# One load queue, an attention with its score products pulled ahead, and plain fp32 products in the first MLP and the second attention

## The chip, the cores and the metric

The kernel runs on one Trainium2 chip, on 8 cores. The batch holds 8 sequences of 256 tokens with 256 features, and each core computes one whole sequence; the weights are given to each core, and no core talks to another. The time is the device time of the slowest of the 8 cores, in microseconds (us). Each core has five engines that run side by side and wait for each other on semaphores: TensorE (PE, products into the 8 banks of PSUM), VectorE (DVE), ScalarE (ACT), GpSimd (POOL, which can't read PSUM) and SyncE (SP, which issues transfers).

## The reference, cut to what matters

```python
def reference(x, ...):
    x = x + attn_a(layernorm(x), ...)   # attention of 16 heads, one shared key/value head, causal; then an MLP
    x = x + ffn(layernorm(x), ...)      # gated, 8-bit weights
    x = x + attn_b(layernorm(x), ...)   # attention of one head
    x = x + ffn(layernorm(x), ...)      # the same weights again

def attn_a(x, ...):
    h = ln(x, ln1_g, ln1_b)
    q, (k, v) = h @ wq + bq, split(h @ wkv + bkv)        # 16 queries of 16, one k and one v of 16
    probs = softmax(causal(q @ k.T * 16 ** -0.5))
    x = (probs @ v) @ wo + bo + x
    return gelu(ln(x, ln2_g, ln2_b) @ wfc + bfc) @ wproj + bproj + x     # wfc 256x1024, wproj 1024x256

def attn_b(x, w_qkv, b_qkv, w_out, b_out):
    q, k, v = split(x @ w_qkv.T + b_qkv)
    return softmax(q @ k.T / 16) @ v @ w_out.T + b_out

def ffn(x, ...):      # gate and up 256x768, down 768x256, all rounded to float8_e4m3fn, with a scale a column
    return ((silu(x @ gate_w * gate_scale) * (x @ up_w * up_scale)) @ down_w) * down_scale
```

All of it is in fp32.

## The kernel before

The program of each engine is written out by hand, in order, with `wait_ge` on semaphores; nothing is scheduled. 256 tokens are two halves (`HALVES`) of 128, and 256 features two tiles (`KT`) of 128. In order of time:

1. **Start.** `x_in` is loaded in two halves. DVE takes the statistics, POOL the power -0.5 (`power`), DVE makes `hn`, PE turns it (`turn`, `turn_apart`), ACT and DVE apply the first affine into `in_full`. The products with `wkv_raw` and `wq_raw` are plain fp32. POOL makes `y` (the input normalised once) and the bases `base1` and `base2` that are added later.
2. **First attention.** Each score block is computed twice. `scores(s)` with the queries on the partitions gives DVE the row maxima (`maxima`, tiles `m`); PE turns these (`turn_maxima`), they are written under the queries in `mid_lo` (the program's `qst`), and `shifted(t)` then gives the scores with keys on the partitions and the maximum already subtracted. ACT takes `exps`, POOL clears the later keys of the diagonal blocks (`clear_later_keys`), and `values(t, b)` multiplies with v and with a column of ones. DVE divides (`normalise`), PE turns the heads, and `head_output` multiplies with `wo_raw`.
3. **First MLP.** The products are made of three fp32r products: each factor is split into a high part (rounded to fp32r) and a low part (the rest), and hi·hi, hi·lo and lo·hi are added in PSUM. ACT rounds `wfc` in four pieces (`round_fc`), and POOL subtracts them (`wfc_low`). The low part of `wproj` is made by ACT (`round_proj`, `negate_proj`) and by a transfer on POOL's queue that adds the raw weight to the negated high part (`proj_low`).
4. **8-bit weights.** Gate, up and down are rounded to 8 bits: DVE adds a grid (`lifted`, `lift_on`), a transfer on POOL's queue takes it off (`drop_grid`), ACT or DVE finish (`undo`).
5. **Gated FFN**, twice (`gated(3, ..)` and `gated(5, ..)`): six tiles, a gate and an up product each of two fp32r products a tile and k, then `down` with the high and the low part of the fused activation (`fhi`, `flo`).
6. **Second attention.** The weights are folded beforehand: `wqk` are the turned query and key weights, their product is `mqk`, and `wvb`·`wout` is `wvo`. The tensors `shift`, `z_hi`, `z_lo` and `bvo` carry the biases. All products on the activations are again of three fp32r products. The tiles g, vw, pb and mqk lie in the memory of `wfc_hi` and `wfc_lo`, so the profile shows them under these names.

The transfers stand on two hardware queues: SP issues x, wkv, wq, wo, wfc, wqkb, wproj, gate, up, down, wvb, wout; ACT issues `columns` (biases and scales by feature, 18.5 KB) and `rows` (four rows, copied to all 128 partitions, 512 KB). POOL's own order at the second layer norm decides when `rstd` comes:

```python
            pool.tensor_tensor(base2[:, :, :], base2[:, :, :], base1[:, :, :], ALU.add).then_inc(E("base2"), 1)
            wfc_low(2)
            wfc_low(3)
            ...
            variance_power(2, 0)
            drop_grid("gate", 0)
            proj_low(0)
            variance_power(2, 1)
```

`wfc_low(c)` waits for `round_fc(c)`, which on ACT stands behind the last exponentials, a table load for the gelu and the copies of `wqk`.

## Time and profile before

| what | value |
|---|---|
| median of 3 runs | 120.17 us (118.94 to 120.68) |
| the profiled execution | 118.9 us |
| its spans on the 8 cores | 111.9 to 117.2 us |
| PE busy | 92.7 us, 79% |
| DVE, ACT, POOL busy | 70.4, 57.3, 34.4 us |

The profile is of core 6, the slowest of that execution, if nothing else is said. Its span of 117.2 us is from the first to the last instruction; the execution's own time is 1.7 us more. Busy times of a PE row overlap: a product's duration is from its issue to its last write, while the next product starts earlier, so the rate of a stream of products is read from the starts. A plain fp32 product of 128x256 shows as two instructions in the trace, an fp32r product as one.

### The profile page before, as it was taken

How to read it: one execution, taken by the hardware profiler on the slowest of the kernel's cores; microseconds unless marked ns; L12 is line 12 of the kernel's file. 1: busy time of each engine (PE TensorE's matmuls, PEld its weight loads, DVE VectorE, ACT ScalarE, POOL GpSimd, SP SyncE). 2: the span in 40 equal slices, each digit the busy share in tenths (PEclk: the TensorE clock that was granted, in tenths of full speed). 3: DMA queues.
4: the chain of work that ended last, by engine and by line, in shares of the span. 5: the costliest groups of instructions: out<-in, count | busy, mean ns of one | idle time of the engine just before them, and what ended most of it. 6: DMA issues, size and time to landing. Idle time of an engine off the chain costs nothing.

```text
span 117.2 us, 1726 instructions; the slowest of 8 cores (111.9 to 117.2 us)
## 1 busy us (share of the span) xinstructions
PE 92.7 (79%) x637; PEld 74.3 (63%) x637; DVE 70.4 (60%) x176; ACT 57.3 (49%) x117; POOL 34.4 (29%) x53
## 2 busy tenths in 40 slices
PE   6809999798799605996996399579999597959980
PEld 2204587565466404785995399279998496629980
DVE  6432268653857306543899962635878745874862
ACT  4304454766261933604779882515763227426810
POOL 6519903465500072543072242000005500120000
PEclk9995899999999995599999959976999999999999
DMA  3989899995000000509506995000000000000002
GB/s 79 151 195 295 224 300 313 313 298 185 6 0 6 3 0 0 134 1 188 124 6 93 244 244 134 0 0 0 0 6 0 3 0 0 0 0 6 3 0 90
DMA packets 7065, 10.67 MB, mean 91 GB/s; under 512 B 784, under 2 KB 5136, under 8 KB 7056
## 3 DMA queue, kind: packets, MB, share of 16 engines
q1 hardware_dynamic: 4848, 6.60, 18.4%
q0 software_dynamic: 1920, 3.41, 14.1%
q10 hardware_dynamic: 288, 0.54, 3.1%
q8 instruction: 5, 0.08, 0.3%
q14 instruction: 4, 0.03, 0.1%
HBM read 7.93 MB, written 0.26 MB: 70 GB/s over the span
## 4 chain that ended last, share of the span: by engine, by line
PE 57%; DVE 14%; DMA 11%; ACT 9%; issue 4%; POOL 3%; SPq 0%; DVEq 0%
PE bank L788 41%; DMA wproj_lo<-in_wproj 6%; DMA x_in<-in_x 5%; PE bank L868 3%; PE bank L879 3%; POOL wfc_lo L241 2%; DVE hn L614 2%; PE bank L799 2%; ACT mid_lo L345 2%; DVE bnst L608 1%; DVE y L723 1%; PE bank L804 1%; PE bank L794 1%; PE bank L859 1%; PE bank L854 1%
## 5 line engine op out<-in xcount | busy, mean ns | idle before, releaser
L220 POOL TENSOR_TENSOR rstd<-mv,neg_half 128x1 f32<-128x1 f32 x8 | 5.1, 640 | 29.6 <-DVE mv L610 29.6
L551 DVE TENSOR_REDUCE m<-bank 128x2 f32<-128x512 f32 (+1 forms) x12 | 8.2, 689 | 4.4 <-PE bank L854 4.2
L794 PE MATMUL bank<-zeros_b 128*128 128x512 bf16 x25 | 9.2, 511 | 1.0 <-DVE zeros_b L493 1.0
L799 PE MATMUL bank<-ident,hn 128*128 128x128 f32 x10 | 2.3, 316 | 9.2 <-DVE hn L614 5.9
L351 ACT ACTIVATE probs<-bank 128x512 f32<-128x512 f32 x12 | 6.8, 597 | 5.5 <-PE bank L868 5.4
L241 POOL TENSOR_TENSOR wfc_lo<-wfc_raw,wfc_hi 128x512 fp32r<-128x512 f32 x4 | 5.0, 1267 | 13.8 <-ACT wfc_hi L341 13.8
L711 DVE SCALAR_TENSOR_TENSOR probs<-bank,columns,probs 128x256 f32<-128x256 f32 x12 | 5.8, 484 | 5.4 <-ACT probs L457 3.3
L457 ACT ACTIVATE probs<-bank,columns 128x256 f32<-128x256 f32 x12 | 5.7, 474 | 6.5 <-PE bank L788 6.3
L799 PEld LDWEIGHTS bank<-ident,hn 128*128 128x128 f32 x10 | 1.3, 153 | 10.9 <-DVE hn L614 6.6
L788 PE MATMUL bank<-in_hi,wfc_hi 128*128 128x256 f32 x24 | 6.2, 287 | 1.9 <-issue 1.0
L788 PE MATMUL bank<-wproj_hi,mid_hi 128*128 128x256 f32 x16 | 5.0, 329 | 2.8 <-DMA wproj_lo<-in_wproj 2.8
L788 PE MATMUL bank<-in_hi,gate_8bit 128*128 128x256 f32 x24 | 5.4, 310 | 2.1 <-DVE wfc_lo L703 1.5
L614 DVE TENSOR_SCALAR hn<-bank,mv,rstd 128x256 f32<-128x256 f32 x4 | 2.2, 542 | 7.6 <-POOL rstd L220 7.6
L374 ACT ACTIVATE in_hi<-bank,columns 128x128 fp32r<-128x128 f32 x4 | 1.7, 456 | 9.5 <-PE bank L804 5.6
L868 PE MATMUL bank<-mid_lo,kst 128*128 128x256 f32 x24 | 5.1, 313 | 1.3 <-ACT mid_lo L345 1.3
L788 PEld LDWEIGHTS bank<-in_hi,wfc_hi 128*128 128x128 f32 x24 | 4.5, 188 | 2.3 <-issue 2.3
L788 PE MATMUL bank<-in_hi,wfc_lo 128*128 128x256 f32 x24 | 5.8, 281 | 0.0
L788 PEld LDWEIGHTS bank<-in_hi,gate_8bit 128*128 128x128 f32 x24 | 4.1, 212 | 2.5 <-DVE wfc_lo L703 1.7
L788 PEld LDWEIGHTS bank<-wproj_hi,mid_hi 128*128 128x128 f32 x16 | 3.7, 232 | 3.0 <-DMA wproj_lo<-in_wproj 3.0
L788 PE MATMUL bank<-wo_raw,ao 128*128 128x256 f32 x16 | 5.5, 481 | 0.0
L788 PE MATMUL bank<-in_lo,gate_8bit 128*128 128x256 f32 x24 | 5.4, 312 | 0.0
L794 PEld LDWEIGHTS bank<-zeros_b 128*128 128x128 bf16 x25 | 2.8, 120 | 4.1 <-issue 2.2
(230 smaller groups left out, 292.8 us busy)
## 6 DMA issues: line engine op xcount, KB each, us to landing
wfc_raw<-in_wfc SPq DMA_DIRECT2D x1, 1024.0 KB, 13.2
wproj_raw<-in_wproj SPq DMA_DIRECT2D x1, 1024.0 KB, 16.0
wproj_lo<-in_wproj POOLq DMA_DIRECT2D x2, 512.0 KB, 7.0
gate_raw<-in_gate_w SPq DMA_DIRECT2D x1, 768.0 KB, 15.6
up_raw<-in_up_w SPq DMA_DIRECT2D x1, 768.0 KB, 16.8
down_raw<-in_down_w SPq DMA_DIRECT2D x1, 768.0 KB, 13.9
gate_raw<-gate_lift POOLq DMA_DIRECT2D x2, 384.0 KB, 4.2
up_raw<-up_lift POOLq DMA_DIRECT2D x2, 384.0 KB, 6.5
```

What stands on the lines that cost most here:

```text
L220: pool.tensor_tensor(dst, src, neg_half[:, 0:dst.shape[1]], ALU.pow).then_inc(E(ok), 1)
L241: pool.tensor_tensor(chunk(w["wfc"][1], c, 4), chunk(raw["wfc"], c, 4), chunk(w["wfc"][0], c, 4).bitcast(F32), ALU.subtract).then_inc(E("w ...
L351: act.activation(probs[t], banks[ST[t % 3]][:, :], ACT.Exp, scale=HD ** -0.5)\
L457: act.activation(silu[:, t, :], banks[pairs[t % 3][0]][:, 0:S], ACT.Silu, scale=col["gate_scale"][:, t:t + 1]).then_inc(E("silu"), 1)
L551: dve.reduce_max(dst, src, axis=AX_X).then_inc(E("max"), 1)
L614: dve.tensor_scalar(hn[:, i, :], src, mv[:, i, 0:1], rstd[:, i:i + 1], ALU.subtract, ALU.mult)\
L711: dve.scalar_tensor_tensor(out=full[:, t, :], in0=banks[pairs[t % 3][1]][:, 0:S], scalar=col["up_scale"][:, t:t + 1], in1=silu[:, t, :], o ...
L788: ins = pe.matmul(o, sta, mov, start=(first and n == 0), stop=(last and n == len(products) - 1))
L794: pe.matmul(banks[b][:, :], zeros_b[:, :], zeros_b[:, :].unsqueeze(1).broadcast_to([P, 4, P]), start=True, stop=True)
L799: ins = pe.transpose(banks[b][:, c0 + P * k:c0 + P * k + P], src[:, tile(k)], ident[:, :])
L868: ins = pe.matmul(o[:, :, odd, :], kst[:, odd, tokens(kh)], qst[:, 2 * s:2 * s + 2, tokens(i)], start=(odd == 0 or not masked), stop=not m ...
L879: ins = pe.matmul(banks[b][32 * j:32 * j + 32, tile(s)], vaug[:, kh, :], probs[t][:, tile(j)], start=(kh == 0), stop=(i == 0 or kh == 1))
```

## The change

It does five things.

- SP issues every load, in this order: x, columns, wkv, wq, wfc, rows, wo, gate, wqkb, up, wproj, down, wvb, wout. ACT issues none.
- In the first attention the score products stand further ahead of the maxima's transposes, the maxima of the second half are turned two pairs at a time, and part of them is written by DVE; `y` is made by DVE; the second query tile's product stands behind the selection of the keys; ACT makes `ao` of the first half.
- Both products of the first MLP are plain fp32 from `raw["wfc"]` and `raw["wproj"]`. `round_fc`, `wfc_low`, `round_proj`, `negate_proj`, `proj_low`, `middle` and the low parts of the second layer norm's output go.
- All products of the second attention are plain fp32, and the splits go. The query's constant is one column (`query_constant`, 128x1) that is added to the negated maximum by a small DVE instruction, where it was a 128x256 product. The products for `z` move from ahead of the first MLP to behind the first FFN, those for `bvo` from there to ahead of the first FFN.
- In both FFNs the last of the six tiles of `down` is one plain fp32 product in place of a high and a low one. `undo` of up's second half goes from ACT to DVE.

```diff
-            for name, src in (("wkv", wkv), ("wq", wq), ("wo", wo), ("wfc", wfc), ("wqkb", w_qk_t), ("wproj", wproj),
-                              ("gate", gate_w), ("up", up_w), ("down", down_w), ("wvb", w_v), ("wout", w_out_t)):
+            load("columns", col_table[:, :], columns)
+            for name, src in (("wkv", wkv), ("wq", wq), ("wfc", wfc)):
+                load(name, raw[name][:, :, :], tiles(src))
+            load("rows", row_table[:, :], rows.partition_broadcast(P))
+            for name, src in (("wo", wo), ("gate", gate_w), ("wqkb", w_qk_t), ("up", up_w), ("wproj", wproj),
+                              ("down", down_w), ("wvb", w_v), ("wout", w_out_t)):
...
-            wfc_low(2)
-            wfc_low(3)
...
             variance_power(2, 0)
-            drop_grid("gate", 0)
-            proj_low(0)
             variance_power(2, 1)
-            drop_grid("gate", 1)
-            proj_low(1)
-            drop_grid("up", 0)
-            drop_grid("up", 1)
-            drop_grid("down", 0)
+            for name in ("gate", "up", "down"):
+                for c in range(2):
+                    drop_grid(name, c)
             variance_power(3, 0)
-            drop_grid("down", 1)
             variance_power(3, 1)
...
-            def fc_tile(c, part, weights, first, last):
-                return accumulate([(banks[FC[c]][:, S * j:S * j + S], wp[:, k, tile(2 * c + j)], part[:, k, :])
-                                   for k in range(KT) for j in range(2) for wp in weights], first=first, last=last)
...
             for c in range(FC_CHUNKS):
...
+                accumulate([(banks[FC[c]][:, S * j:S * j + S], raw["wfc"][:, k, tile(2 * c + j)], in_full[:, k, :])
+                            for k in range(KT) for j in range(2)]).then_inc(E("fc"), 1)
...
+                pe.wait_ge(E("gelu"), c + 1)
+                return accumulate([(banks[PROJ[j]][:, 0:H], full[:, t, tokens(j)], raw["wproj"][:, t, :])
+                                   for t in (2 * c, 2 * c + 1)], first=False, last=(c == FC_CHUNKS - 1))
...
+            def query_constant(i):
+
+                o = banks[(3, 0)[i]][:, S:S + 1]
+                accumulate([(o, in_full[:, k, tokens(i)], shift[:, KT + k:KT + k + 1]) for k in range(KT)]
+                           + [(o, ident[:, :], shift[:, 2 * KT:])]).then_inc(E("cq"), 1)
```

Three places show the new order. First SP's queue, the loads up to the attention's (in the rows, `in_` names the tensor in memory). Before:

```order
L182 DMA x_in<-in_x 128x256 x2
L182 DMA wkv_raw<-in_wkv 128x2x48
L182 DMA wq_raw<-in_wq 128x2x256
L182 DMA wo_raw<-in_wo 128x2x256
L182 DMA wfc_raw<-in_wfc 128x2x1024
```

After:

```order
L181 DMA x_in<-in_x 128x256 x2
L181 DMA columns<-in_columns 128x37
L181 DMA wkv_raw<-in_wkv 128x2x48
L181 DMA wq_raw<-in_wq 128x2x256
L181 DMA wfc_raw<-in_wfc 128x2x1024
L181 DMA rows<-in_rows 128x1024
L181 DMA wo_raw<-in_wo 128x2x256
```

The two loads that ACT issued at its start now stand third and seventh on SP.

Second PE in the middle of the first attention. `kst,mid_lo` with `mask_b,ident_b` is one `scores`, `ident,m0` and `ident,m1` are turned maxima, `mid_lo,kst` is one `shifted`, `probs,vaug` are `values`. Before:

```order
L859 MATMUL bank5<-ident,m0 128x128 x4
L852 MATMUL bank4<-kst,mid_lo 128x512
L854 MATMUL bank4<-mask_b,ident_b 128x2x128
L868 MATMUL bank0<-mid_lo,kst 128x2x128 x2
L852 MATMUL bank6<-kst,mid_lo 128x512
L854 MATMUL bank6<-mask_b,ident_b 128x2x128
L868 MATMUL bank1<-mid_lo,kst 128x2x128 x2
L859 MATMUL bank5<-ident,m0 128x128 x4
L852 MATMUL bank3<-kst,mid_lo 128x512
L854 MATMUL bank3<-mask_b,ident_b 128x2x128
L868 MATMUL bank2<-mid_lo,kst 128x2x128 x2
```

After:

```order
L791 MATMUL bank5<-ident,m0 128x128 x4
L784 MATMUL bank4<-kst,mid_lo 128x512
L786 MATMUL bank4<-mask_b,ident_b 128x2x128
L784 MATMUL bank6<-kst,mid_lo 128x512
L786 MATMUL bank6<-mask_b,ident_b 128x2x128
L799 MATMUL bank0<-mid_lo,kst 128x2x128 x2
L799 MATMUL bank1<-mid_lo,kst 128x2x128 x2
L791 MATMUL bank5<-ident,m0 128x128 x4
L784 MATMUL bank3<-kst,mid_lo 128x512
L786 MATMUL bank3<-mask_b,ident_b 128x2x128
L784 MATMUL bank4<-kst,mid_lo 128x512
L786 MATMUL bank4<-mask_b,ident_b 128x2x128
```

A second `scores` now stands between each turn of the maxima and the `shifted` that waits for it.

Third POOL around the second layer norm; `rstd<-mv,neg_half` is the power. Before:

```order
L258 TENSOR_TENSOR base2<-base2,base1 128x512
L241 TENSOR_TENSOR wfc_lo<-wfc_raw,wfc_hi 128x512 x2
L220 TENSOR_TENSOR rstd<-mv,neg_half 128x1
L269 DMA gate_raw<-gate_lift0 128x768
L276 DMA wproj_lo<-in_wproj 128x4x256
L220 TENSOR_TENSOR rstd<-mv,neg_half 128x1
```

After:

```order
L240 AFFINE_SELECT probs<-probs 128x512 x6
L251 TENSOR_TENSOR base2<-base2,base1 128x512
L223 TENSOR_TENSOR rstd<-mv,neg_half 128x1 x2
L260 DMA gate_raw<-gate_lift0 128x768
L260 DMA gate_raw<-gate_lift1 128x768
```

Nothing stands between `base2` and the powers any more, and the transfers stand behind both.

## Rows read from the trace of the kernel before

**Rows 1.** The page: busy time of PE; granted clock in 40 slices.

```profile
PE 92.7 (79%) x637; PEld 74.3 (63%) x637; DVE 70.4 (60%) x176; ACT 57.3 (49%) x117; POOL 34.4 (29%) x53
...
PEclk9995899999999995599999959976999999999999
```

**Rows 2.** The chain that ended last, in order of time: start us, us, what.

```profile
1.22 6.14 DMA x_in<-in_x
...
41.60 2.48 POOL wfc_lo L241 x2
44.08 0.53 POOL rstd L220
...
59.31 6.93 DMA wproj_lo<-in_wproj
```

**Rows 3.** Issues of transfers: queue, count, size, us from issue to landing.

```profile
rows<-in_rows ACTq DMA_DIRECT2D x1, 512.0 KB, 7.0
...
wq_raw<-in_wq SPq DMA_DIRECT2D x1, 256.0 KB, 9.0
...
wkv_raw<-in_wkv SPq DMA_DIRECT2D x1, 48.0 KB, 7.8
```

**Rows 4.** Windows of core 6, PE: stretch, length, busy (instructions), granted clock, DMA.

```profile
11.04:12.81 1.77, 1.77 (x5) 0.55 0.97 259
16.96:38.00 21.04, 18.91 (x187) 1.00 0.51 165
38.00:55.43 17.43, 11.04 (x58) 0.80 0.28 51
45.24:50.25 5.01, 5.01 (x13) 0.51 0.32 78
...
55.43:61.19 5.76, 5.76 (x48) 1.00 0.33 76
61.19:71.46 10.27, 7.44 (x51) 0.83 0.84 174
71.46:73.19 1.73, 1.73 (x11) 1.00 0.72 178
71.46:76.89 5.43, 3.41 (x18) 1.00 0.23 57
84.20:87.02 2.82, 2.82 (x26) 1.00 0.02 6
87.02:90.49 3.47, 3.47 (x19) 1.00 0.00 0
92.62:100.71 8.09, 7.25 (x60) 1.00 0.00 0
```

**Rows 5.** Window of core 0, PE, the products with wkv.

```profile
8.45:9.42 0.97, 0.97 (x5) 1.00 1.13 358
```

**Rows 6.** Timeline of PE, core 6: start, us, instruction, [idle before, releaser].

```profile
21.18 0.47 PE L868 MATMUL bank<-mid_lo,kst 128*128 128x256 f32 x2 [0.41 <-ACT mid_lo L345]
...
23.54 0.51 PE L868 MATMUL bank<-mid_lo,kst 128*128 128x256 f32 x2 [0.50 <-ACT mid_lo L345]
...
31.04 0.44 PE L859 MATMUL bank<-ident,m 128*128 128x128 f32 x2 [0.81 <-DVE m L551]
...
45.24 0.69 PE L799 MATMUL bank<-ident,hn 128*128 128x128 f32 x2 [5.27 <-DVE hn L614]
...
51.83 1.84 PE L788 MATMUL bank<-columns,wqk 128*128 128x1 f32 x16
...
53.98 0.41 PE L804 MATMUL bank<-ident,hn 128*128 128x128 f32 x2
...
66.28 0.38 PE L788 MATMUL bank<-wproj_hi,mid_hi 128*128 128x256 f32 x1 [2.83 <-DMA wproj_lo<-in_wproj]
```

**Rows 7.** Groups by line: count | busy us, mean ns | idle before, releaser.

```profile
L551 DVE TENSOR_REDUCE m<-bank 128x2 f32<-128x512 f32 (+1 forms) x12 | 8.2, 689 | 4.4 <-PE bank L854 4.2
...
L588 DVE TENSOR_TENSOR gate_raw<-gate_raw,gate_lift 128x768 f32<-128x768 f32 x2 | 1.9, 947 | 0.0
...
L593 DVE TENSOR_SCALAR down_8bit<-down_raw 128x768 fp32r<-128x768 f32 x2 | 1.1, 552 | 0.0
```

More of the change, by code:

```diff
@@ L78, in build @@
         raw = {n: sb(f"{n}_raw", s) for n, s in (shapes | shapes8).items()}
-        w = {n: [sb(f"{n}_{part}", shapes[n], F32R) for part in ("hi", "lo")] for n in ("wfc", "wproj")}
-        g_hi, vw_hi, pb_hi, mqk_hi = (w["wfc"][0][:, :, S * n:S * n + S] for n in range(4))
-        g_lo, vw_lo, pb_lo, mqk_lo = (w["wfc"][1][:, :, S * n:S * n + S] for n in range(4))
-        mqk = [mqk_hi, mqk_lo]
-        wvo = [sb(f"wvo_{part}", [P, KT, H], F32R) for part in ("hi", "lo")]
+        g, vw, mqk, wvo = (raw["wfc"][:, :, S * n:S * n + S] for n in range(4))
         w8 = {n: sb(f"{n}_8bit", s, F32R) for n, s in shapes8.items()}
@@ L325, in _, with query @@
                 .then_inc(E("k_hi"), 1)
-            act.activation(v_t[VT, :], banks[3][VT, 0:S], ACT.Identity, bias=col["bkv"][VT, :]).then_inc(E("v_t"), 1)
-            for k in range(KT):
+            def query(k):
                 act.wait_ge(E("q"), k + 1)
@@ L698, in _ @@
             norm(3, 1, proj_out[1])
[L699 removed]
             split_second(3, 7, 5)
[L702 to L704 removed]
+            undo("up", 1)
             def gated(n, pairs):
@@ L959, in _ @@
             values(7, 3).then_inc(E("pv"), 1)
+            pe.wait_ge(E("m_dve"), 3)
             pe.wait_ge(E("exp"), 8)
             shifted(10)
-            pe.wait_ge(E("attn"), 1)
-            turn(5, attn[:, 0, :]).then_inc(E("ts"), 1)
+            pe.wait_ge(E("raw"), 1)
+            for j in range(4):
+                ins = pe.transpose(banks[4][:, tile(j)], att_raw[0][:, tile(j)], ident[:, :])
+            ins.then_inc(E("ta"), 1)
             pe.wait_ge(E("exp"), 9)
             shifted(11, masked=True)
-            values(8, 7)
             pe.wait_ge(E("raw"), 2)
@@ L1008, in _ @@
+            head_output(0, 0, 1).then_inc(E("wo"), 1)
+            pe.wait_ge(E("ao1"), 1)
+            head_output(1, 4, 0, last=False)
+            pe.wait_ge(E("ao1"), 2)
+            head_output(1, 4, 1).then_inc(E("wo"), 1)
+            pe.wait_ge(E("base2"), 1)
+            residual(0, PROJ[0], base2)
+            for k in range(KT):
+                head_output(0, PROJ[0], k, last=False)
+            turn_weights(1, 6)
             pe.wait_ge(E("hn_0"), 2)
             turn(7, hn[:, 0, :]).then_inc(E("T_0"), 1)
-            pe.wait_ge(E("ao"), 2)
@@ new lines, in _ @@
+            pe.wait_ge(E("in4_11"), 1)
+            pe.wait_ge(E("scaled"), 2)
+            for r in range(KT):
+                accumulate([(banks[(5, 6)[r]][:, 0:S], mqk[:, k, tile(r)], in_full[:, k, :]) for k in range(KT)])\
+                    .then_inc(E("g"), 1)
+            query_constant(1)
+            for k in range(KT):
+                pe.wait_ge(E(("g_act", "g_dve")[k]), 1)
+                for i in range(HALVES):
+                    ins = pe.matmul(banks[(3, 0)[i]][:, 0:S], g[:, k, tokens(i)], in_full[:, k, :],
+                                    start=(k == 0), stop=(k == 1))
+                    if k == 1:
+                        ins.then_inc(E("sb"), 1)
@@ new lines, in _, with values_out @@
+            pe.wait_ge(E("wvo_kept"), 1)
+            def values_out(i):
+                accumulate([(banks[(1, 7)[i]][:, 0:H], in_full[:, k, tokens(i)], wvo[:, k, :]) for k in range(KT)])\
+                    .then_inc(E("vw"), 1)
+            values_out(0)
+            pe.wait_ge(E("pb"), 1)
+            turn(4, pb[:, 0, :]).then_inc(E("pt"), 1)
+            values_out(1)
+            pe.wait_ge(E("pb"), 2)
+            turn(2, pb[:, 1, :]).then_inc(E("pt"), 1)
+            pe.wait_ge(E("vw_act"), 1)
```

541 lines of the change are left out of this document (210 added, 331 removed).

## The prediction, made before the changed kernel was run

> **What bounds the kernel now.** I read the page first: PE is busy for 79% of the span, and its clock falls in some slices, to the lower level (1.2 GHz, 0.5 of the full 2.4) for stretches at 44 to 50 us and near 67 us [rows 1]. So neither "PE-bound" nor "latency-bound" holds for the whole. The chain in order of time says where the end is set by something else [rows 2]: the input's second half lands at 7.36 us, POOL's two subtractions for `wfc` and the power behind them stand ahead of the second layer norm, and the transfer for `wproj_lo` holds the MLP. The timeline gives what PE lost there: 5.27 us before 45.24, 2.83 us before 66.28, and in the attention short waits of 0.41, 0.50 and 0.81 us for turned maxima and their copies [rows 6]. The windows then give each stage its length and its clock [rows 4]. I cost the change by stage, on core 6.
>
> **The price of a product.** Eight instructions, four plain fp32 products of 128x256, take 1.73 us, 0.43 us each; 48 fp32r products of the first MLP take 5.76 us, 0.12 each, so a set of three costs 0.36 [rows 4]. Plain fp32 costs 0.07 us more per product and saves every split.
>
> **Start.** The two loads on ACT's queue run beside x; `rows` has 512 KB, issued at 1.2 us, and takes 7.0 us [rows 3], and x's second half lands at 7.36 [rows 2]. On core 0, PE starts its first products at 8.45 and not 11.04 [rows 4, 5]: a core whose x is early. With `rows` behind wfc I expect x early on all cores and the first product at 8.3 on the slowest, 2.7 us earlier; bounds are 7.6 (x right behind its first half) and 11.0 (no gain). PE is then idle for less time, so the four wkv instructions take 0.97 us [rows 5] and not 1.77 at a clock of 0.55 [rows 4], 0.8 less. The moved second query product and the stack behind it on DVE cost 0.2. DVE's two `y` instructions stand in its wait for `k_hi`. `wkv` and `wq` took 7.8 and 9.0 us to land [rows 3]; they are ahead of the large loads and must land by 8.3 and 9.3. **-3.3 us.**
>
> A rule speaks against one queue. By the Trainium skill, DMA: Bandwidth & Descriptors, section Issuing engines are not separate DMA queues, all transfers run on the same 16 engines and several issuers only save issue time; by that alone the merged queue gives nothing and costs the two issues that ACT did. The same page, section Queues, rings and completion order, lets each engine alternate between queues packet by packet, and by that x shared its engines with `rows` and no longer does. The trace bears out the second: the two cores differ in when x lands, and `rows` is in flight all that time.
>
> **First attention.** From the first score product to the last values product PE needs 21.04 us, 18.91 of it busy; 2.13 is idle [rows 4], among it the waits above [rows 6]. In the new order a second `scores` stands behind each turn of the maxima, so the wait has cover of about 0.4 us; the last maxima's copy no longer waits behind a copy of `att_raw`. Two products with wo (0.87 us) leave this stretch for the next. Taking all idle out gives -3.0. Walking the new order with the durations of the rows (maxima 0.69 us on DVE [rows 7]) I come to 17.1 us, -4.0. I take **-3.5**. Bounds are -0.9 (only the products move) and -5.0. DVE has now 12 maxima and three copies in this order; its 8.2 us [rows 7] leave room.
>
> **Second layer norm.** This stretch has 17.43 us [rows 4]. POOL's power no longer waits for ACT's rounding: 5.27 idle goes [rows 6]. With it goes the cause of the lower clock: 5.01 us of PE work run at 0.51 [rows 4], at the full level they take half, -2.5. The 20 tiny products for `z` (51.83 to 53.98, 2.15 us [rows 6]) leave. The affine of the second half is shared by ACT and DVE and has no low part: -0.35. The two products with wo come in, +0.87. What is late next is DVE's chain of statistics, power and norm, under the base2 products; it costs nothing as long as these 1.3 us stand there. **-9.4**, bounds -8 and -10.
>
> **First MLP.** Before: 5.76 and 10.27 us [rows 4], with 2.83 of waiting [rows 6] and a clock of 0.83. After: 32 plain products at 0.43, 13.8 us, without a wait if the gelu (one pair per 1.73 us of PE) keeps up and wproj has landed long before. **-2.2.** Cores that waited less gain less; those start from a shorter span.
>
> **To the first gate product.** 5.43 us now [rows 4]. `mqk` and its turn stay on the path; the DVE step for `mqk`'s low part is replaced by `undo` of up, 0.55 us [rows 7]. The products for `bvo` take the place of warming products. **-0.1.** The grid's addition takes 0.95 us on DVE for half a weight [rows 7], the two steps ahead of it about as much; all of it but one pair of these steps now stands under the MLP, some 10.3 us of its first 11.2, and is done about 1 us before the first half's statistics come.
>
> **FFNs.** The last tile of `down` is one product of 0.43 where two of 0.12 stood, and it is the fifth tile's low part that comes before it; half 0's end is +0.35 us in each FFN, against `down`'s 2.82 us for 24 products [rows 4]. **+0.7.**
>
> **Second attention.** Under its layer norm PE did 3.47 us [rows 4]; it now does `z` and `wvo`, 3.9: +0.4. The query constant's six tiny products come between the two turns. From the first g product to the first `out`: 8.09 us now, at full clock [rows 4]. After: g 4 products and constant (2.4), scores 4 (1.7), maximum and its small addition (0.6), exponential (0.5), the second half's turn, values products and copies under it, `out` 2 (0.9), with latencies 7.9: -0.1 or so. **+0.3**, bounds -1 and +1.5; the new 128x1 addition has no row of its own and I put it between 0.15 and 0.3 us.
>
> **Sum.** 118.9 - 3.3 - 3.5 - 9.4 - 2.2 - 0.1 + 0.7 + 0.3 = **101.4 us**. The profiled execution is 1% under the median of 120.17; I keep the sum as it stands, since the start on the slowest core is what varies between executions.
>
> **Rivals.** (1) *The start doesn't gain.* x lands late because all cores load at once, not because of `rows`, or wq lands no earlier than 11.2. Then -3.3 becomes about -0.5: 104.2. For it: the loads' landing times are far above their size, on a queue that is always full. Against: core 0. 15%. It is also where the Trainium skill's section on issuing engines would end. (2) *The attention keeps its length.* The chain maxima, turn, copy, shifted, exponential is as long as before and PE merely waits elsewhere, now behind a DVE that also copies. Only the 0.87 us leave: 104.0. 12%. (3) *The grid work is late.* The grid transfers start later than before, under the MLP, and the first FFN waits for up's second half: each transfer more than 3 us late costs as much; about 103.5. 5%. (4) *Slower.* Plain fp32 work alone brings PE's clock to the lower level, as it is at 45.24 to 50.25, where the same instructions run at 0.51 [rows 4]. Some 58 plain products from the first MLP to the end of the second attention cost 0.43 more each, 25 us: 126. It decides above 46 products at the low level, which eat the gain and 2% more. Against: the eight instructions at 71.46 are plain fp32 and run at 1.00 [rows 4], and the fall at 45 follows 5 us of idleness. 3%. The forecast itself: 65%.
>
> **How the numbers follow.** The likeliest is 101.4. Its own bounds and the first three rivals, alone, give 98.5 to 105.5. A difference of 2% is about what a measurement of this kernel can tell from none. Faster by more: 0.96; within 2%: 0.02; slower: 0.02.
>
> **What would show it.** The first wkv product near 8 us on all cores; the last values product about 17.5 us after the first score product; idle before the second layer norm's first turn under 1 us and a granted clock near 1.00 from there to the MLP's end; the MLP's two stages at 13.8 us without a wait; first gate product near 58. I am wrong if the attention's chain or the loads still set the pace, or if the clock stays low in dense plain fp32.

## The result, and the profile after

The changed kernel takes **111.28 us** (median; 111.00 to 111.33), the kernel before 119.90 in the same comparison (118.94 to 120.68): ratio 0.927, 95% interval 0.910 to 0.943. It is faster, as forecast, but the gain is 8.6 us where 17.5 were forecast, and 111.28 lies outside 98.5 to 105.5. The profiled execution took 111.26, with a span of 109.3 on core 5, the slowest; the other cores span 102.2 to 106.2. Before, the cores were 111.9 to 117.2. A ratio with an interval is taken from fast executions alone (those in which neither half of the chip, cores 0 to 3 and 4 to 7, ran over 1% longer than the other at a lower clock); a median is of all executions of a kernel.

The page of the changed kernel, core 5 (busy time; granted clock in 40 slices, against [rows 1]):

```profile
PE 96.7 (88%) x579; PEld 75.4 (69%) x579; DVE 61.2 (56%) x156; ACT 47.3 (43%) x99; POOL 24.4 (22%) x45
...
PEclk9999999999999999999999759997555579999999
```

PE is busier than before, 96.7 us against 92.7, though it executes fewer instructions: part of the time was not taken away, it was turned into slow work. The two low stretches of [rows 1] at 44 to 50 and near 67 us are gone. Two others stand in the line: near 61 to 65, in the first FFN, where core 6 before had a short one too (76 to 80 us in [rows 1]), and from 74 to 89 us, in the second attention, where the kernel before had the full clock.

Windows of core 5 (stretch, length, busy (instructions), granted clock, DMA share, GB/s), the answer to [rows 4]:

```profile
8.81:10.58 1.77, 1.77 (x5) 1.00 0.93 259
15.31:34.20 18.89, 18.56 (x187) 1.00 0.71 227
34.20:41.79 7.59, 6.90 (x39) 1.00 0.00 0
41.79:55.68 13.89, 13.89 (x65) 1.00 0.70 172
55.68:61.39 5.71, 3.41 (x17) 1.00 0.00 0
...
61.39:71.89 10.50, 10.50 (x72) 0.84 0.00 0
71.89:80.02 8.13, 7.08 (x40) 0.71 0.00 0
80.02:92.42 12.40, 12.05 (x39) 0.64 0.01 1
```

The stages where waits were removed are as forecast: the second layer norm stretch has 7.6 us (17.43 before, [rows 4]) and the MLP 13.9 without a wait. The last two rows are the miss: the second attention's layer norm takes 8.13 us at a clock of 0.71 (5.60 before, 87.02 to 92.62), and the stretch from the first g product to DVE's first use of `out` 12.40 at 0.64 (8.09 before at 1.00).

PE in the second attention, core 5 and then core 4, the fastest core (start, length, line, operation; in brackets idle before):

```profile
71.89 1.84 PE L717 MATMUL bank<-columns,wqk 128*128 128x1 f32 x16
...
74.04 2.55 PE L717 MATMUL bank<-wout_raw,wvb_raw 128*128 128x256 f32 x8
...
77.65 0.98 PE L717 MATMUL bank<-shift,in_full 128*128 128x1 f32 x4 [0.63 <-ACT in_full L428]
...
80.02 3.75 PE L717 MATMUL bank<-in_full,wfc_raw 128*128 128x256 f32 x8 [0.43 <-ACT in_full L430]
...
84.70 3.76 PE L1081 MATMUL bank<-in_full,wfc_raw 128*128 128x256 f32 x8
```

```profile
70.78 1.97 PE L717 MATMUL bank<-wout_raw,wvb_raw 128*128 128x256 f32 x8
...
75.31 3.32 PE L717 MATMUL bank<-in_full,wfc_raw 128*128 128x256 f32 x8 [0.43 <-ACT in_full L430]
...
79.37 1.97 PE L1081 MATMUL bank<-in_full,wfc_raw 128*128 128x256 f32 x8
```

Eight plain instructions take 1.97 us at 2.4 GHz (core 4, wvo and scores) and 3.75 at 1.2 GHz. Core 5 fell behind the twenty one-column products for z and did not recover for 14 us; core 4 fell only at g and was back for the scores. Every core has such a stretch, each of its own length: from the end of the first FFN to the first use of `out` the eight cores take 16.7 to 20.5 us. Cores 1, 3 and 6 take 20.5 us there like core 5. Against core 4, 7.1 us shorter in all, core 5 loses 3.8 there, 1.7 at the start and 1.5 in the first FFN.

### The profile page after: what moved, and what is told of

Same layout as the page of the kernel before. It is cut to its first block, busy times and chain, and to the rows that moved or that the text cites. A ratio compares the mean times of both kernels' runs of the same rounds, so it can differ in the third digit from the quotient of the medians.

```text
span 109.3 us, 1559 instructions; the slowest of 8 cores (102.2 to 109.3 us)
## 1 busy us (share of the span) xinstructions
PE 96.7 (88%) x579; PEld 75.4 (69%) x579; DVE 61.2 (56%) x156; ACT 47.3 (43%) x99; POOL 24.4 (22%) x45
## 4 chain that ended last, share of the span: by engine, by line
PE 76%; DVE 10%; ACT 4%; DMA 4%; issue 3%; SPq 0%; DVEq 0%
PE bank L717 45%; PE bank L1021 4%; DMA x_in<-in_x 4%; PE bank L799 3%; PE bank L1081 3%; PE bank L810 3%; PE bank L912 2%; PE bank L728 2%; PE bank L791 2%; PE bank L733 2%; PE bank L786 2%; PE bank L780 1%; PE bank L909 1%; PE bank L784 1%; PE bank L1027 1%
## 5 line engine op out<-in xcount | busy, mean ns | idle before, releaser
L717 PE MATMUL bank<-in_full,wfc_raw 128*128 128x256 f32 x40 | 10.9, 435 | 1.0 <-ACT in_full L354 0.6
L717 PEld LDWEIGHTS bank<-in_full,wfc_raw 128*128 128x128 f32 x40 | 8.5, 218 | 2.9 <-issue 0.8
L415 ACT ACTIVATE probs<-bank,columns 128x256 f32<-128x256 f32 x12 | 5.7, 475 | 6.4 <-PE bank L717 6.3
L717 PE MATMUL bank<-wproj_raw,probs 128*128 128x256 f32 x32 | 7.1, 379 | 0.0
L717 PEld LDWEIGHTS bank<-wproj_raw,probs 128*128 128x128 f32 x32 | 6.1, 190 | 0.8
L240 POOL TENSOR_SCALAR_AFFINE_SELECT probs<-probs 128x512 f32<-128x512 f32 x6 | 3.8, 636 | 8.0 <-ACT probs L329 8.0
L368 ACT ACTIVATE probs<-bank,columns 128x256 f32<-128x256 f32 x8 | 3.4, 472 | 4.8 <-PE bank L717 4.8
L717 PE MATMUL bank<-in_lo,up_8bit 128*128 128x256 f32 x24 | 5.3, 304 | 0.0
L717 PE MATMUL bank<-in_hi,up_8bit 128*128 128x256 f32 x24 | 5.2, 303 | 0.0
L1021 PE MATMUL bank<-down_8bit,mid_lo 128*128 128x256 f32 x20 | 5.0, 298 | 0.0
L1021 PE MATMUL bank<-down_8bit,mid_hi 128*128 128x256 f32 x20 | 4.3, 280 | 0.0
## 6 DMA issues: line engine op xcount, KB each, us to landing
down_raw<-in_down_w SPq DMA_DIRECT2D x1, 768.0 KB, 20.5
```

The source lines that it names most:

```text
L240: pool.affine_select(out=p, in_=p, compare_op=ALU.is_ge, fill=0.0, base=0, pattern=[[0, 4], [1, P]], channel_multiplier=-1).then_inc(E("cl ...
L368: ins = act.activation(full[:, t, :], banks[FC[c]][:, S * j:S * j + S], ACT.Gelu_apprx_tanh, bias=col["bfc"][:, t:t + 1])
L415: act.activation(silu[:, t, :], banks[pairs[t % 3][0]][:, 0:S], ACT.Silu, scale=col["gate_scale"][:, t:t + 1]).then_inc(E("silu"), 1)
L717: ins = pe.matmul(o, sta, mov, start=(first and n == 0), stop=(last and n == len(products) - 1))
L1021: pe.matmul(banks[DOWN[j]][:, 0:H], src[:, t, tokens(j)], w8["down"][:, t, :], start=(t == 0 and ok == "fhi"), stop=False)
```

## The experiments

All ratios are against the kernel before on the same chip; four runs shared a chip each. The changed kernel itself was run twice more: 109.3 us in the second batch (before 120.04) and 110.75 in the last (before 120.19; ratio 0.918, 0.910 to 0.927).

### Batch 1: what brings the clock down, and the start

**z_in_mlp.** In place of the loop for z behind the FFN, z in three pieces, into bank 4:

```diff
             for c in range(FC_CHUNKS):
+                if c > 0:
+                    shift_products(c - 1)
                 accumulate([(banks[FC[c]][:, S * j:S * j + S], raw["wfc"][:, k, tile(2 * c + j)], in_full[:, k, :])
```

> The changed kernel, but the twenty one-column products for z stand in three pieces between the four fc chunks of the first MLP (their copy to shift behind the last gelu), not ahead of the wvo products. In the changed kernel cores 1, 3, 5 and 6 show the lower clock from the wvo products on (8 instructions in 2.55 to 2.76 us), the others only from the g products on. Theory Z (these small products bring the clock down on those cores): all cores keep the full clock through wvo (1.97 us) and fall at the g products like cores 0, 2, 4 and 7 do; the MLP is 2.2 us longer, the stretch from FFN to first g product 1 to 1.5 us shorter, since the norm's chain then ends last, and the slowest core gains 2 to 3 us at the full clock: 109 to 110.5 us. Theory W (the waits bring it down, and there is now a wait of 1.2 us more ahead of the first turn): the clock is low from wvo or the turn on, 112 to 113 us. Theory P (plain fp32 work in the second attention lowers the clock, whatever stands ahead): low in the g products on all cores, 111 to 112.5 us.

Measured: 109.47 us (108.10 to 111.27; before 118.75). In the profile, its fastest execution, five of eight cores stay at the full clock throughout, with spans of 101.3 to 101.7; the others have 103.3 to 106.2. No core falls ahead of the first g product, where four do in the changed kernel's profile, and two run g at the lower clock, where all eight do. The waits are still there and one is longer. Core 0, at the full clock:

```profile
73.53 0.44 PE L728 MATMUL bank<-ident,hn 128*128 128x128 f32 x2 [1.21 <-DVE hn L595]
74.53 0.58 PE L717 MATMUL bank<-shift,in_full 128*128 128x1 f32 x4 [0.56 <-ACT in_full L428]
...
76.04 1.97 PE L717 MATMUL bank<-in_full,wfc_raw 128*128 128x256 f32 x8 [0.43 <-ACT in_full L430]
```

Z holds in part: without the small products a fall is rarer, and it still occurs; in the other five executions the slowest core spans 107.2 to 109.3 us.

**warm_waits.** Products of `zeros_b` in the two waits:

```diff
             turn(4, hn[:, 0, :]).then_inc(E("T_0"), 1)
...
+            warm(0, 3)
             pe.wait_ge(E("shift"), 1)
...
             turn_apart(2, 1, hn[:, 1, :]).then_inc(E("T_1"), 1)
+            warm(0, 2)
             pe.wait_ge(E("in4_10"), 1)
```

> The changed kernel with 3 products of zeros_b (128x512, bf16) between the first half's turn and the query constant, and 2 between the second half's turn and the g products, where PE waits 0.83 and 0.43 us for copies. Theory W (these waits bring the clock down): cores 0, 2, 4 and 7 run the g and score products at the full clock (8 instructions in 1.9 us, not 3.3 to 3.8) and become 2 to 3 us shorter; cores 1, 3, 5 and 6, which fall earlier, recover sooner or stay. Slowest core 108.5 to 111. Theory Z (the small z products alone): no core changes, 111.3. Theory P (plain fp32 itself): no core changes, 111.3 to 111.8.

Measured: **106.60 us** (106.18 to 108.62), below every expectation. The small z products are still there, and core 5 of this kernel still falls behind them; but it is back by the query constant:

```profile
72.16 3.26 PE L717 MATMUL bank<-wout_raw,wvb_raw 128*128 128x256 f32 x8
...
75.63 1.05 PE L723 MATMUL bank<-zeros_b 128*128 128x512 bf16 x3
...
77.98 1.97 PE L717 MATMUL bank<-in_full,wfc_raw 128*128 128x256 f32 x8
...
80.36 1.97 PE L1083 MATMUL bank<-in_full,wfc_raw 128*128 128x256 f32 x8
```

wvo is slow (3.26 us), g and scores are not. In the profile five of the eight cores fall ahead of the query constant, and all eight run g and the scores at the full clock (8.37 us from the first g product to the first use of `out`): five dense products in waits of 0.83 and 0.43 us do what 14 us of PE's own work did not do on core 5 above. P is refuted: the same plain fp32 products run at the full clock.

**z_and_warm.** Both edits, and 5 more zeros_b products behind wvo.

> Both edits together, and 5 more products of zeros_b behind wvo, where PE would wait for the second layer norm's first half. If what stands ahead of the second attention sets its clock (Z and W together), all cores have the granted clock near 1.00 from the FFN to the second FFN, the first g to first out takes 7.2 us and not 12.4 on the slowest core, the stretch ahead of it about 5.7 and not 8.1, and the MLP is 2.2 longer: 105 to 106.5 us. If plain fp32 products lower the clock by themselves (P), the g and score products stay at half clock and it takes 110 to 113 us.

Measured: 106.02 us (105.83 to 106.52), ratio 0.900 (0.894 to 0.905). The clock is near 1.00 in the second attention on all cores. Its price is the 2.2 us of z in the MLP, of which 1.1 come back in the second attention's layer norm, so it gains little over warm_waits. Seven of the eight cores fall in the first FFN in its profile (10.4 to 10.5 us, 8.95 on the core that doesn't), where two did in z_in_mlp with the same products on PE.

**loads_before.** The loads as they were; SP has the old order of the weights again, and ACT issues two:

```diff
...
+            act.dma_start(col_table[:, :], columns).then_inc(E("loaded_columns"), 16)
+            act.dma_start(row_table[:, :], rows.partition_broadcast(P)).then_inc(E("loaded_rows"), 16)
```

> The changed kernel with the loads as before: columns and rows issued by ACT, the weights in the old order on the other queue. Theory Q (rows beside x delays the second half of x): the first wkv product stands near 11 us on the slowest core and between 8.5 and 11 on the others, not at 8.81 and 7.5 to 8.4; 113 to 114 us, or 2 us over the changed kernel. Rival (the start does not gain from the order of loads): 111 to 111.6 us, with the same first product.

Measured: 114.94 us, ratio 0.977 (0.965 to 0.988), and the first product at 8.6 to 11.3 us. Q holds, and the loss is larger than its own 3 us (the changed kernel has ratios of 0.918 and 0.927). Part of it stands elsewhere: the MLP takes 14.1 to 15.1 us on its eight cores, not 13.9, at a third clock value that the last section shows; that the loads bring it is not shown. PE on core 4 there:

```profile
8.61 0.66 PE L726 MATMUL bank<-ident,hn 128*128 128x128 f32 x2 [3.59 <-DVE hn L475]
...
10.79 1.91 PE L715 MATMUL bank<-in_full,wkv_raw 128*48 128x256 f32 x4 [0.24 <-DVE in_full L479]
```

The later x is, the longer PE idles ahead of it, and the products that follow run at half rate (1.91 us, 1.03 on core 0 of [rows 5]).

### Batch 2: what keeps the clock down, and a fast version

**after_again.** The changed kernel.

> The changed kernel itself, unedited, beside the other runs of this batch. It was measured at 111.3 us on another chip; the kernels of the batch before this were set against the kernel before alone. Expected 110.5 to 111.5 us here, with a lower clock in the second attention on every core.

Measured: 109.30 us (107.81 to 109.69).

**scores_fp32r.** It leaves out the splits, so its sums are not the kernel's:

```diff
-                accumulate([(banks[(5, 6)[r]][:, 0:S], mqk[:, k, tile(r)], in_full[:, k, :]) for k in range(KT)])\
+                accumulate([(banks[(5, 6)[r]][:, 0:S], mqk[:, k, tile(r)], in_hi[:, k, :])
+                            for k in range(KT) for _ in range(3)])\
```

and the same for the scores, with g, mqk and the input in fp32r tiles.

> The changed kernel with the g and score products of the second attention (16 plain fp32 instructions of 256 columns, two of them a product) written as three fp32r products each of the same operands, so 24 and no split: the sums there are three times too large, and the splitting is left out; it is a kernel for the time alone. Waits and small products stay. Theory P (a plain fp32 stretch holds the lower clock once it has fallen, fp32r does not): the clock is back within 3 to 4 us of the first g product, as in the first FFN, g to first out is 8 to 9 us on the slowest core and not 11.3; 108 to 109.5 us. Theory W (only what stands ahead and between decides): the low stretch stays as long, and since three fp32r products take 0.36 us for 0.43 at the full clock and 0.64 for 0.87 to 0.94 at the lower one, 1.5 us are saved at most: 109.5 to 110.5 us.

Measured: 110.00 us (109.16 to 110.42), ratio 0.922 (0.902 to 0.943): not faster than the changed kernel. g and scores on core 4:

```profile
78.98 2.90 PE L718 MATMUL bank<-in_hi,mqk_r 128*128 128x256 f32 x12 [0.43 <-ACT in_hi L431]
...
82.81 2.91 PE L1084 MATMUL bank<-in_hi,g_r 128*128 128x256 f32 x12
```

Twelve fp32r instructions take 2.9 us in both places, 0.24 each, twice the 0.12 of [rows 4]: the clock stays low through them as it does through plain ones. On cores 0 and 7 the full clock lasts to the first g product and falls in this row of fp32r products. So g and the scores need not be plain fp32 for the clock to fall there or to stay low.

**constant_ahead.** `query_constant(1)` ahead of the g loop, one line moved.

> The changed kernel with the second half's query constant (six one-column products) ahead of the g products, not between them and the score products, so that 16 plain fp32 products of 256 columns stand in a row behind it. Theory S (one-column products among the dense ones hold the clock down): recovery comes within the row, and the score products run at the full clock (1.97 us for 8, not 3.76) on cores 1, 3, 5, 6 too; 108.5 to 110 us. Theory P (plain fp32 at the lower clock does not bring it back): as the changed kernel, 111 us, since the constant's 0.7 us only changes its place. The score products then wait for g's copies 0.3 us more.

Measured: 109.35 us, as after_again. On core 6 the row of g is slow and the scores are not:

```profile
79.96 3.76 PE L717 MATMUL bank<-in_full,wfc_raw 128*128 128x256 f32 x8
83.52 2.01 PE L1081 MATMUL bank<-in_full,wfc_raw 128*128 128x256 f32 x8
```

So S has the row it wanted: within an unbroken stretch the clock comes back, in 3.6 us. The two cores that had fallen ahead of it take 19.2 us for the second attention, where such cores take 20.5 in the changed kernel; but the constant adds 0.7 us ahead of g at the full clock and 1.3 at half rate, and the median shows no gain. Whether one-column products between dense ones delay the return is not decided by it.

**best1.** Made for speed: five dense products as in warm_waits, `warm(0, 14)` for `warm(0, 10)` at the start, 2 and 3 around the third layer norm's second turn, and on DVE:

```diff
             query_low(0)
-            query_low(1)
             stack(0, 0)
+            query_low(1)
...
             stats(3, 1, proj_out[1])
-            split_low(3, 0)
+            undo("up", 1)
             norm(3, 1, proj_out[1])
+            split_low(3, 0)
             split_second(3, 7, 5)
-            undo("up", 1)
```

> A version made for speed: the changed kernel with the 3 and 2 zeros_b products in the second attention's waits, 14 instead of 10 of them at the start, 2 and 3 around the second turn of the third layer norm; DVE's first stack copy ahead of the second query's low part; and DVE's undo of up's second half ahead of the norm of the second half, with the norm ahead of the first half's low part. Expected by the parts against warm_waits (106.6 us): start at the full clock on late cores 0.8, first scores 0.4 earlier, the wait of 1.79 us ahead of the first gate product about 0.8 shorter, the first FFN at the full clock 1.5 on most cores: 103.5 to 104.5 us. If the clock of the first FFN stays low all the same: 105 to 105.5.

Measured: **102.81 us** (102.69 to 103.11), ratio 0.863 (0.848 to 0.877), the fastest of all versions. All cores span 99.3 to 100.9 us in the profile; four of them still fall behind the z products and are back by g. The first rows of its core 0 show the start, and the clock line that of its slowest core:

```profile
1.06 6.11 PE L723 MATMUL bank<-zeros_b 128*128 128x512 bf16 x14 [1.06 <-DVE zeros_b L449]
7.01 0.38 PE L728 MATMUL bank<-ident,hn 128*128 128x128 f32 x2
...
8.75 1.03 PE L717 MATMUL bank<-in_full,wkv_raw 128*48 128x256 f32 x4 [0.71 <-ACT in_full L297]
```

```profile
PEclk9999999999999999999999999999679999999999
```

The wkv products take 1.03 us on all eight cores, not 1.84 as on core 5 above. But the added products are not free here: DVE has finished `hn` at 5.4 us for the first half, and the first turn, without a wait, stands behind the fourteen zeros_b products at 7.01. The first wkv product comes at 8.75, where cores 0 and 2 of the changed kernel have it at 7.46.

### Batch 3: parts alone

**orders_only.** best1 without any added zeros_b product.

> The changed kernel with only the three orders of best1 on DVE (the first stack copy ahead of the second query's low part, the undo of up's second half ahead of the second half's norm, this norm ahead of the first half's low part) and none of its added zeros_b products. It parts what best1 gained (102.8 us against 109.3 for the changed kernel in the same batch) into orders and clock. By the theory that the clock holds most of it: 0.4 us earlier first scores, 0.8 to 1.0 us earlier first gate product, so 107.7 to 108.3 us, with the second attention still at the lower clock in part on all cores. If orders hold most of it: under 106 us.

Measured: 106.85 us (106.10 to 107.69; before 119.19), 1.7 to 3.8 us under the changed kernel by the ratios of the medians (0.896, and 0.911, 0.921 and 0.928 in its three batches). The stages of the profile give 1.9 us for the orders without any clock, more than the 1.2 to 1.4 that I gave them: 0.4 ahead of the first scores, and 4.26 us for 5.72 from the MLP's end to the first gate product. Three cores show no low stretch at all, and no core falls in the first tiles of the first FFN, where 14 of 24 do in the three profiles of the changed kernel at 1.5 us each (the wait ahead of them is now 1.07 us, not 1.79). A shorter wait is worth more than its length here.

**before_one_queue.** The kernel before with `columns` behind x and `rows` behind wfc on SP, all else as it was.

> The kernel before with one part of the change alone: columns and rows leave ACT's queue and go on the one queue of loads, columns behind x, rows behind wfc; the weights keep their old order. The part was forecast at -3.3 us. If the start is carried to the end: first wkv product at 7.5 to 8.8 us on all cores, and 116 to 117.5 us against some 120. If a later bound takes it back (the transfer for wproj_lo and the rounding of wfc set the second layer norm and the MLP, and their loads now stand behind rows): first product as early, but 118.5 to 120 us.

Measured: 115.99 us, ratio 0.979 (0.971 to 0.988), 3.2 us by the medians (2.5 by the ratio), where this term was forecast at 3.3. The first wkv product stands at 7.8 to 8.0 us on all eight cores.

**no_dummies_ln5.** `warm(3, 6)` and `warm(3, 1)` ahead of the last FFN taken out of the changed kernel.

> The changed kernel without the seven zeros_b products ahead of the last FFN (6 ahead of the first turn of its layer norm, 1 between the two), so that PE waits there for some 2.3 us for DVE and POOL, with neither one-column products nor plain fp32 work in it. Theory W (waits alone bring the clock down): the first tiles of the last FFN run at the lower clock on most cores for 3 to 4 us, 1.5 to 2 us longer: 110.5 to 111.5 us against 109.3. If waits alone do not matter and it takes the one-column products or plain fp32: unchanged, 109 to 109.6 us.

Measured: 112.31 us (110.44 to 113.54). All eight cores now fall in the last FFN. Core 5:

```profile
91.60 0.44 PE L728 MATMUL bank<-ident,hn 128*128 128x128 f32 x2 [1.78 <-DVE hn L595]
92.46 0.69 PE L733 MATMUL bank<-ident,hn 128*128 128x128 f32 x2 [0.42 <-DVE hn L595]
93.72 0.76 PE L717 MATMUL bank<-in_hi,gate_8bit 128*128 128x256 f32 x2 [0.57 <-DVE in_hi L620]
```

Removing work from PE that computes nothing costs 1.3 to 2.9 us a core: from the first use of `out` to the end they take 18.2 to 19.8 us, about 16.9 in the changed kernel. (This batch had no run of the changed kernel; against its other three the medians are 1.0 to 3.0 us apart.) The second turn takes 0.69 us where it took 0.44, and the fp32r tiles behind it are slow until 98.97. No one-column product is near, and the plain fp32 products ahead of the wait of 1.78 us ran at the full rate (8 in 1.97 us): waits alone do it.

**best2.** best1 with the first half's turn between the halves of wvo, in place of three zeros_b products, and three of PE's waits put later.

> Version best1 with two steps more: the first half's turn stands between the two halves of wvo, so that the second half covers the copy of the turned input (no zeros_b products there, wvo's copy by ACT behind the turned inputs), and PE waits for ACT's last copies (bvo, cur2, mqk) just ahead of the tiles that overwrite their banks, not ahead of the whole FFN. Expected: first g product 0.8 us earlier against the FFN's end, first gate product 0.3 earlier: 101.6 to 102.2 us against 102.8. If the clock falls again, since three dense dummies are gone: 103 to 105 us.

Measured: 103.59 us (103.03 to 104.08), ratio 0.870 (0.862 to 0.878); four cores span 97.6 to 98.2, the slowest three 100.9 to 101.1. The fallen ones decide. On core 6 there is no wait from the FFN's end on:

```profile
66.83 1.84 PE L717 MATMUL bank<-columns,wqk 128*128 128x1 f32 x16
...
68.97 1.11 PE L717 MATMUL bank<-wout_raw,wvb_raw 128*128 128x256 f32 x4
...
70.20 1.89 PE L717 MATMUL bank<-wout_raw,wvb_raw 128*128 128x256 f32 x4
...
74.33 3.23 PE L717 MATMUL bank<-in_full,wfc_raw 128*128 128x256 f32 x8
```

So a busy PE is not enough: behind twenty one-column products the same four instructions take 1.11 and then 1.89 us. Waits and one-column products each bring the clock down.

### Batch 4: beside the changed kernel on one chip

**control.** The changed kernel.

> The changed kernel, unedited, as the measure for the three others on this chip: 109 to 111.5 us.

Measured: 110.75 us (109.08 to 111.30).

**clock_only.** best1 without its orders: zeros_b products alone, 4 more at the start and 10 in waits.

> The changed kernel with added zeros_b products alone and no other order: 14 instead of 10 at the start, 2 and 3 around the second turn of the third layer norm, 3 and 2 in the waits of the second attention. They stand in waits and lengthen the path by 0.5 us or less. By the theory that the lower clock is the gap: all stages at a granted clock of 0.95 to 1.00 and 104 to 105.5 us, 5 us under the control. If the gap lies in the work itself: at most 1.5 us under the control.

Measured: **104.52 us** (103.21 to 104.97), ratio 0.871 (0.860 to 0.883), under the control by adding work: 6.2 us by the medians, 5.6 by the ratios. Seven of eight cores never fall; the eighth, core 2, falls ahead of g and is back at it. Core 0, the two stages of the second attention:

```profile
68.50:75.19 6.69, 6.50 (x45) 1.00 0.01 2
75.19:83.56 8.37, 7.88 (x40) 1.00 0.00 0
```

**dve_more.** Three copies of 128x352 on DVE ahead of the maxima of scores 5, 7 and 9.

> The changed kernel with three more copies on VectorE in the first attention (128x352, some 0.4 to 0.5 us each, into tiles that nothing reads), ahead of the maxima of scores 5, 7 and 9. If TensorE's own work sets the length of the first attention: the stretch from the first score product to the last values product grows by 0 to 0.4 us from 18.9. If the chain of maxima through VectorE sets it, as the forecast's walk had it: by 1.2 to 1.5 us.

Measured: 110.48 us, no difference to the control. From the first score product to the end of the last values, core 0 of the control and of this kernel:

```profile
13.30:32.21 18.91, 18.58 (x187) 1.00 0.80 247
```

```profile
13.61:33.21 19.60, 18.58 (x187) 1.00 0.74 236
```

0.69 us longer for 1.32 us more on DVE (12.17 and 13.49 busy), between the two expectations: PE's own 18.58 us set the length, and the chain through DVE is only some 0.6 us behind (1.32 less 0.69).

**best3.** The z products in fours between the single products of wvo.

> Version best1, but the twenty one-column products for z stand in pieces of four between the single products of wvo (eight instructions of 256 columns), the first half's turn ahead of the last of them, with 1 and 2 zeros_b products in the waits, and PE's waits for ACT's last copies put just ahead of the tiles that need the banks. If one-column products hurt only in a block: no core falls, spans of 97.5 to 98.5 us on all cores and 100.5 to 101.2 us. If any 2 us with that many of them do: like best2, 103 to 104 us.

Measured: 104.31 us (103.47 to 104.43), ratio 0.876 (0.871 to 0.882). Five cores span 98.0 to 99.9, three fell and span 101.3 to 101.6. Spreading the one-column products does not protect the clock.

## Why the prediction was wrong

On the slowest core (6 before, 5 after), by its own terms:

| step | forecast | measured |
|---|---|---|
| start, to the first score product | -3.3 | -1.65 |
| first attention | -3.5 | -2.15 |
| second layer norm stretch | -9.4 | -9.84 |
| first MLP | -2.2 | -2.14 |
| to the first gate product | -0.1 | +0.28 |
| FFNs | +0.7 | +0.76 |
| second attention | +0.3 | +6.84 |

The sum of the last column is -7.9, the difference of the spans (117.2 and 109.3); the forecast's is -17.5, so 9.6 us are missing.

**The failed step is the second attention**, 6.5 of the 9.6 us. I had written "8.09 us now, at full clock" and carried the full clock into the new stage without asking what stands there now. The waits are not new. Core 6 of the kernel before, ahead of its first g product:

```profile
91.33 0.44 PE L804 MATMUL bank<-ident,hn 128*128 128x128 f32 x2 [0.47 <-DVE hn L614]
92.62 0.36 PE L788 MATMUL bank<-in_hi,wfc_hi 128*128 128x256 f32 x1 [0.85 <-ACT in_hi L434]
```

All eight cores of the kernel before, and all eight of before_one_queue, have these two waits and the full clock behind them. Between wvo and the turns they had 256-column products (`bvo`, the broadcast `shift`). The change takes these out and puts twenty one-column products behind the FFN and six between the turns, with waits of 0.83 and 0.43 us. Behind this, 21 of 24 cores in the three profiles of the changed kernel have the lower clock at g or the scores, and two of eight in z_in_mlp, where the twenty are gone. best2 and best3 show falls behind the small products, no_dummies_ln5 that longer waits do it alone. clock_only gives the price of all falls on one chip, those of the start and of the first FFN too: 5.6 to 6.2 us. In its trace the two stages take 6.69 and 8.37 us at the full clock, against 6.0 and 7.9 in my working: the walk was 1.2 us short, the clock on core 5 is the other 5.5 (20.53 against 15.06). Core 0 of the control, which does not fall there and has no added products, takes 15.05 too. Why one core falls and another with the same products does not stays open.

**The bound was wrong too.** I gave this term -1 to +1.5, and the only rival with a fallen clock blamed plain fp32 work (rival 4, 3%). That rival is refuted: the MLP's 13.9 us of plain fp32 ran at 1.00, scores_fp32r is no faster, and warm_waits runs the same plain products at the full clock. A stage at the lower level takes up to its whole PE time more: 7.25 us of it stand in the last row of [rows 4], so the bound had to reach some +7, and not +1.5. No rival led to 111 us.

**Start.** The mechanism is right and, alone in before_one_queue, of the forecast size, 3.2 against 3.3. So the two cores of [rows 4, 5] were read rightly, and rival 1 is out. Of the two rules of the Trainium skill's DMA: Bandwidth & Descriptors it is the one in Queues, rings and completion order that the gain agrees with, not the one on issuing engines; that the packets of two queues alternate is seen in no run. What missed on core 5 is the part on the clock. The first product came at 8.81 (8.3 forecast), 2.2 us earlier than before, but the wkv products took 1.77 us and not the 0.97 of the term. My cause for this, PE's idle time, is not enough. Core 5, and core 1, which waited longer:

```profile
6.63 0.66 PE L728 MATMUL bank<-ident,hn 128*128 128x128 f32 x2 [1.11 <-DVE hn L477]
...
8.81 1.84 PE L717 MATMUL bank<-in_full,wkv_raw 128*48 128x256 f32 x4 [0.24 <-DVE in_full L481]
```

```profile
6.08 0.41 PE L728 MATMUL bank<-ident,hn 128*128 128x128 f32 x2 [1.36 <-DVE hn L477]
...
7.95 1.03 PE L717 MATMUL bank<-in_full,wkv_raw 128*48 128x256 f32 x4 [0.45 <-DVE in_full L481]
```

Core 1's last zeros_b products ahead of x had come to the full rate (ten in 3.66 us), core 5's had not (4.45 us). The rest, 0.6 us where 0.2 were forecast, is DVE, where the second query's low part stands ahead of the first stack copy: from the first wkv to the first score product the changed kernel takes 5.70 us at the full clock, before_one_queue 5.11 and orders_only, which turns these two round, 5.27. Six of eight cores have the first score product at 13.2 to 13.7 us, near the forecast; two had 15.0 and 15.3.

**First attention.** 18.9 us, not 17.5. My walk of the chain came out below PE's own busy time: 18.91 in [rows 4] less the 0.87 that leave is 18.0, a floor that stood in the row; other instructions came in for the two (187 in both windows), and it is 18.56. Taking all idle out gives -3.0, as the text itself said before it chose more. dve_more shows the chain just behind. Rival 2 (the length stays) did not occur either.

**Right in mechanism and near in size:** the second layer norm stretch, where the idle and the half clock went as said and the first affine leaves 0.6 us of idle; the MLP without a wait; the FFNs. The grid work of rival 3 was in time but for the last undo on DVE, behind which PE waits 1.79 us. Behind this wait core 5 has the lower clock in the first FFN (0.84), as 14 of 24 cores have, and none in orders_only and clock_only, where it is shorter or filled; the FFN term hides it, since the first FFN of core 6 before had a fall too, 10.13 us against 10.50; without a fall it takes 8.95.

**The maximum over cores** was not in the sum. Which cores fall differs from execution to execution: spans of 101.4 to 109.3 us occur in the changed kernel's executions, and no run shows what decides it. The time is that of the worst of eight, so a fall that some cores escape still costs nearly its full price.

## What to carry to other kernels

When a change shortens other engines' work, look at each stage for what PE will do just ahead of its dense products, and price a possible fall of the clock at the stage's own PE time, not at zero, even where the kernel before ran it at the full clock. Waits and one-column products both count against it. Dense products without a use, put into waits that exist anyway, gained some 6 us here; where they outlast the wait, as the fourteen at the start do on cores whose x is early, they cost what they outlast it by. And a forecast of a stage can't be below the busy time that the engine already has in it.

## What the runs showed of the hardware

- The clock falls and returns at different places on different cores of the same execution. In the changed kernel the longest wait ahead of a fall in the second attention was 0.83 us, and on core 6 of best2 there was none; six cores of z_in_mlp kept the full clock behind waits of 1.21, 0.56 and 0.43 us.
- Once low, it stayed low through 14 us of mixed work on core 5, but came back within 3.6 us of unbroken 256-column products (constant_ahead) and behind three 512-column ones (warm_waits).
- At the very start the granted clock reads 1.00 while the rate is the lower one. Core 5 of the changed kernel:

```profile
1.06:5.50 4.44, 4.44 (x10) 1.00 0.65 118
```

  Ten products of 512 columns in 4.44 us are 0.44 each, half rate (0.22 from start to start in the six at 93 us), and the wkv window at 8.81, also 1.00, holds products of half rate. Durations have to be read beside the column.
- In some executions the dense MLP ran at a third value. loads_before, core 4:

```profile
44.66:51.64 6.98, 6.98 (x32) 1.00 0.60 148
51.64:60.00 8.36, 8.36 (x34) 0.84 0.66 161
```

  In warm_waits the clock stood at 0.81 in every window of 1 us from 50 to 57 us on core 5. The Trainium skill, TensorE: Matmul & The Clock Gate, section Seeing it yourself, names a third state of 13/16 of the full clock for a whole die, set by its current under dense work on several cores; 0.81 agrees with it. On core 5 of warm_waits it cost 0.9 us in the MLP's second half (7.98 for 7.07), and it came in none of the three profiles of the changed kernel and not in best1. Why in those two kernels is open.
